# Gating the last four chunks singly, moving the second choices into the next weighing, and three sequences' additions to VectorE

### What is the reference?

```python
h = tokenizer(x)                                   # 5-tap convolution, relu, normalisation by channel
n = layernorm(h)
q, k, v = split(n @ qkv_w + qkv_b)                 # 16 heads of 8
attn = softmax(q . k[13 neighbours] + rpb)         # every token sees 13 neighbours
h = h + (attn . v[13 neighbours]) @ proj_w + proj_b
z = layernorm(h)
probs = softmax(z @ Wg + bg)                       # 8 experts
top2 = two largest of probs
h = h + sum over e in top2: probs[e] * (gelu(z @ W1[e] + b1[e]) @ W2[e] + b2[e])
```

### What does the change do?

- `GATED`: chunks 12 to 15 are each a group of their own (before, 12 and 13 were a pair). GpSimd sends chunk 12 and later ones two iterations after their own, not three.
- The second choices of a group run in the next iteration, between the pieces of the weighing. The slot steps, which stood there, run after the weighing, around the first step of the softmax and the products. The ranks run on TensorE after the spread, ahead of the scores, and are written to bank 5 in place of bank 3.
- GpSimd adds the first sequence of chunk 14 and all before it; VectorE adds the second sequence of chunk 14 and both of chunk 15, each right after its chunk's weighing.

```diff
-GATED = [(c, c + 1) for c in range(0, NC - 2, 2)] + [(NC - 2,), (NC - 1,)]
+ALONE = NC - 4
+GATED = [(c, c + 1) for c in range(0, ALONE, 2)] + [(c,) for c in range(ALONE, NC)]
...
+POOL_ADDS = {c: (0, 1) for c in range(NC)} | {NC - 2: (0,), NC - 1: ()}
...
+        def add_step(eng, c, b, i, semaphore, done):
+
+            if i == 2:
+                eng.wait_ge(semaphore, done + 2)
+            to, other, n = STEPS[i]
+            into, more = (view(pv, C, CT * j + L * b, [CT, n], [1, L]) for j in (to, other))
+            return eng.tensor_tensor(into, into, more, ALU.add)
...
+        STEPS = ((0, 4, 4), (8, 10, 2), (0, 2, 2))
...
             def add_up(c):
 
-                for b in range(CB):
+                for b in POOL_ADDS[c]:
                     pool.wait_ge(s_pv, NG * c + SPB * (b + 1))
...
-                if inside(-3) and c - 3 < NC - 2:
+                if inside(-3) and c - 3 < ALONE:
                     send(c - 3)
-                if inside(-2) and c - 2 >= NC - 2:
+                if inside(-2) and c - 2 >= ALONE:
                     send(c - 2)
...
             def attention(c, par, inside):
                 def between(g):
...
-                    if g in (2, 3) and c - 2 in ENDS_WITH:
-                        ranks(ENDS_WITH[c - 2], g == 2)
...
+                if c - 2 in ENDS_WITH:
+                    ranks(ENDS_WITH[c - 2], c)
                 if inside(1):
                     scores(c + 1)
...
+            def add_up(c):
+                for b in range(CB):
+                    if b not in POOL_ADDS[c]:
+                        dve.wait_ge(s_pv, NG * c + SPB * (b + 1))
+                        for i in range(ADDS):
+                            add_step(dve, c, b, i, s_add_dve, added_by_dve(c, b) - ADDS).then_inc(s_add_dve, 1)
...
             def attention(c, par, inside):
-                def slots_between(g):
-                    if c - 2 in ENDS_WITH and 4 <= g:
-                        for i in ((0,), (1,), (2, 3), (4, 5))[g - 4]:
-                            slot_step(ENDS_WITH[c - 2], i)
+                picked = ENDS_WITH.get(c - 2)
+                gated = ENDS_WITH.get(c - 1)
+
+                def second_picks(g):
+                    if picked is not None and g < 4:
+                        for i in ((1,), (2,), (3, 4), (5, 6))[g]:
+                            gate_pick(picked, 1, i)
 
                 if inside(0):
-                    weigh(c, par, slots_between)
...
+                    weigh(c, par, second_picks)
+                    add_up(c)
...
                 if inside(2):
                     products(c + 2, par, 0)
+                if picked is not None:
+                    slot_step(picked, 0)
+                    slot_step(picked, 1)
                 if inside(1):
                     softmax_less_max(c + 1)
+                if picked is not None:
+                    slot_step(picked, 2)
                 if inside(2):
                     products(c + 2, par, 1)
-                gated = ENDS_WITH.get(c - 1)
+                if picked is not None:
+                    for i in range(3, SLS):
+                        slot_step(picked, i)
...
                 if gated is not None:
-                    gate_pick_all(gated, 0)
+                    first_picks(gated)
                 if inside(1):
                     softmax_lower(c + 1)
-                if gated is not None:
-                    gate_pick_all(gated, 1)
```

More of the change, by code:

```diff
@@ L280, in tower @@
         s_add = sem("s_add")
+        s_add_dve = sem("s_add_dve")
         s_proj = sem("s_proj")
@@ L393, in group_sent, with added_by_pool, added_by_dve @@
                 eng.wait_ge(s_scat[c % 4], ROUTES * (c // 4 + 1))
+        def add_step(eng, c, b, i, semaphore, done):
[4 more added lines that the diff above has]
+            return eng.tensor_tensor(into, into, more, ALU.add)
+        def added_by_pool(c, b):
+            return ADDS * sum((d, e) <= (c, b) for d in range(NC) for e in POOL_ADDS[d])
+        def added_by_dve(c, b):
+            return ADDS * sum((d, e) <= (c, b) for d in range(NC) for e in range(CB) if e not in POOL_ADDS[d])
         def tiles_of(i):
@@ L415, in tower @@
         ACT_HI = (1, 2)
-        ADDS = 3 * CB
+        STEPS = ((0, 4, 4), (8, 10, 2), (0, 2, 2))
+        ADDS = len(STEPS)
         SUMS = (0, 1, 8, 9, 12)
@@ L639, in add_up @@
             def add_up(c):
-                for b in range(CB):
+                for b in POOL_ADDS[c]:
                     pool.wait_ge(s_pv, NG * c + SPB * (b + 1))
[L643 to L647, removed]
+                    for i in range(ADDS):
+                        add_step(pool, c, b, i, s_add, added_by_pool(c, b) - ADDS).then_inc(s_add, 1)
             def last_products(c, par):
@@ L774, in scores @@
                 wait(pe, s_sc, SMS * n)
-                wait(pe, s_slot, SLS * (sum(cs[-1] <= n - 3 for cs in GATED) - 1) + 1)
                 for j0, nj, b in ((0, JA, 2), (JA, JB, 3)):
@@ L794, in spread @@
                     wait(pe, s_pv, NG * c + g - 1)
+                    if g == 0:
+                        wait(pe, s_slot, SLS * (sum(cs[-1] <= c - 3 for cs in GATED) - 1) + 1)
                     if g == 1:
@@ L808, in project @@
                 for b in range(CB):
-                    pe.wait_ge(s_add, ADDS * c + 3 * b + 3)
+                    if b in POOL_ADDS[c]:
+                        pe.wait_ge(s_add, added_by_pool(c, b))
+                    else:
+                        pe.wait_ge(s_add_dve, added_by_dve(c, b))
                     for t in range(2 * b, 2 * b + 2):
@@ L834, in gate_logits, with ranks @@
                 ins.then_inc(s_lg, 1)
-            def ranks(i, first):
+            def ranks(i, c):
                 n = tiles_of(i)
[L839 to L845, removed]
+                pe.wait_ge(s_g, GS * i + GS)
+                wait(pe, s_slot, SLS * i)
+                pe.wait_ge(s_pv, min(NG * c + NG - 1, NG * NC))
+                r = bank[5][0:TT, RANKS:RANKS + n * NE].rearrange("p (t e) -> p t e", t=n)
+                nc.tensor.matmul(r, before[:, :], chosen[:, 0:n, :], start=True, stop=False)
+                for t in range(1, n):
                     nc.tensor.matmul(r[:, t:n, :], ones16[:, :], chosen[:, 0:n - t, :], start=False, stop=False)
-                if not first:
-                    nc.tensor.matmul(r, ones16[:, :], view(counted, TT, 0, [0, n], [1, NE]), start=False, stop=True
-                                     ).then_inc(s_rank, 1)
+                nc.tensor.matmul(r, ones16[:, :], view(counted, TT, 0, [0, n], [1, NE]), start=False, stop=True
+                                 ).then_inc(s_rank, 1)
             def attention(c, par, inside):
@@ L1451, in gate_pick, with first_picks @@
                 ins.then_inc(s_pr if (j, i) == (0, 6) else s_hot if (j, i) == (1, 5) else s_g, 1)
-            def gate_pick_all(group, j):
+            def first_picks(group):
                 for i in range(1, 7):
-                    gate_pick(group, j, i)
+                    gate_pick(group, 0, i)
             def slot_step(group, i):
@@ L1462, in slot_step @@
                     V.tensor_tensor(slot[:, 0:n, :],
-                                    bank[3][0:TT, RANKS:RANKS + n * NE].rearrange("p (t e) -> p t e", t=n),
+                                    bank[5][0:TT, RANKS:RANKS + n * NE].rearrange("p (t e) -> p t e", t=n),
                                     view(region, TT, 0, [0, n], [1, NE]), ALU.add).then_inc(s_slot, 1)
@@ L1486, in attention @@
             def attention(c, par, inside):
-                def slots_between(g):
-                    if c - 2 in ENDS_WITH and 4 <= g:
-                        for i in ((0,), (1,), (2, 3), (4, 5))[g - 4]:
-                            slot_step(ENDS_WITH[c - 2], i)
-                if inside(0):
-                    weigh(c, par, slots_between)
-                elif c - 2 in ENDS_WITH:
-                    for i in range(6):
-                        slot_step(ENDS_WITH[c - 2], i)
+                picked = ENDS_WITH.get(c - 2)
[4 more added lines that the diff above has]
+                            gate_pick(picked, 1, i)
+                if inside(0):
+                    weigh(c, par, second_picks)
+                    add_up(c)
+                else:
+                    for g in range(4):
+                        second_picks(g)
                 if inside(2):
                     products(c + 2, par, 0)
+                if picked is not None:
+                    slot_step(picked, 0)
+                    slot_step(picked, 1)
                 if inside(1):
                     softmax_less_max(c + 1)
+                if picked is not None:
+                    slot_step(picked, 2)
                 if inside(2):
                     products(c + 2, par, 1)
-                gated = ENDS_WITH.get(c - 1)
+                if picked is not None:
+                    for i in range(3, SLS):
+                        slot_step(picked, i)
                 if inside(-1):
```

### What did one profiled run look like?

One profiled execution on the slowest core, in us unless ns is written; L12 is line 12 of the kernel. 1 busy time (PEld: TensorE's weight loads), 2 busy tenths in 40 slices (PEclk: granted clock), 3 DMA queues, 4 the chain that ended last, 5 costly groups with the idle time before them and its releaser, 6 DMA issues.

```text
span 830.2 us, 17245 instructions
## 1 busy us (share of the span) xinstructions
PE 633.5 (76%) x5057; PEld 417.5 (50%) x5058; DVE 635.9 (77%) x1284; ACT 414.7 (50%) x924; POOL 539.1 (65%) x520
## 2 busy tenths in 40 slices
PE   7965568889888889888889873049999999999000
PEld 3543125546535555445555443027877878787000
DVE  4657578898988988988899784238888888888265
ACT  3467435434555344555432333037777777777243
POOL 6468514556967878886887877716777777777200
PEclk9987579999989999998999997569999999999655
DMA  6444100000000000000000151522333333331597
GB/s 188 130 137 152 52 0 1 1 1 3 25 26 27 24 14 17 26 27 26 20 17 17 48 217 39 129 72 80 94 89 87 86 90 93 81 91 36 130 263 205
DMA packets 79301, 59.43 MB, mean 72 GB/s; under 512 B 8638, under 2 KB 73767, under 8 KB 78736
## 3 DMA queue, kind: packets, MB, share of 16 engines
q1 hardware_dynamic: 66800, 41.15, 17.7%
q0 software_dynamic: 10848, 16.81, 6.9%
q10 hardware_dynamic: 1600, 0.81, 0.4%
HBM read 31.80 MB, written 28.30 MB: 72 GB/s over the span
## 4 chain that ended last, share of the span: by engine, by line
PE 45%; DVE 22%; issue 11%; POOL 7%; ACT 7%; SPq 5%; DMA 3%; DVEq 0%; POOLq 0%; ACTq 0%
DVE qk L1326 8%; PE banks L800 5%; DVE chan L1365 5%; PE banks L801 5%; POOL slots L635 4%; PE banks L784 3%; PE banks L917 3%; PE banks L933 3%; PE banks L931 3%; PE banks L918 3%; PE banks L919 3%; PE banks L935 3%; PE banks L755 2%; POOL results L677 2%; SPq L528 2%
## 5 line engine op out<-in xcount | busy, mean ns | idle before, releaser
L647 POOL TENSOR_TENSOR chan<-chan 128x504 f32<-128x504 f32 (+1 forms) x96 | 153.4, 1618 | 83.2 <-DVE chan L1365 80.6
L677 POOL DMA_INDIRECT results<-pool_mem,ids x147 | 154.6, 1052 | 77.2 <-issue 47.0
L1365 DVE TENSOR_TENSOR chan<-banks,v 128x819 f32<-128x819 f32 x128 | 125.9, 1007 | 34.5 <-PE banks L801 32.0
L800 PE MATMUL banks<-p_hi,head_expand 128*128 128x504 f16 (+1 forms) x256 | 96.9, 379 | 55.1 <-issue 47.4
L635 POOL DMA_INDIRECT slots<-xrow,idx x96 | 95.3, 992 | 29.3 <-issue 25.6
L1186 ACT ACTIVATE chan<-banks,cols 128x384 f32<-128x384 f32 x196 | 103.8, 581 | 18.7 <-PE banks L919 7.9
L1589 DVE SCALAR_TENSOR_TENSOR chan<-chan 128x384 f16<-128x384 f32 x196 | 105.2, 557 | 4.5 <-ACT chan L1193 1.0
L1326 DVE TENSOR_TENSOR qk<-banks,k 128x2772 f32<-128x2772 f32 x32 | 97.0, 3035 | 8.1 <-ACT q_copy L1089 8.1
L931 PE MATMUL banks<-qk,chan 128*128 x588 | 102.5, 219 | 0.9 <-DVE chan L1589 0.8
L933 PE MATMUL banks<-qk,chan 128*128 x588 | 102.2, 219 | 0.0
L935 PE MATMUL banks<-qk,chan 128*128 x588 | 102.0, 219 | 0.0
(11 more groups left out here) (217 smaller groups left out, 1418.9 us busy)
## 6 DMA issues: line engine op xcount, KB each, us to landing
pool_mem<-slots SPq DMA_DIRECT2D x49, 198.0 KB
qk<-results SPq DMA_DIRECT2D x32, 252.0 KB
pool_mem<-in_L_ffn_W_dram SPq DMA_DIRECT2D x16, 256.0 KB, 3.0
w_halves<-pool_mem SPq DMA_DIRECT2D x32, 128.0 KB, 2.1
out_dram<-tokens SPq DMA_DIRECT2D x16, 252.0 KB
qk<-in_x_dram SPq DMA_DIRECT2D x15, 256.0 KB, 3.2
qk<-w_halves SPq DMA_DIRECT2D x1, 3072.0 KB, 11.7
results<-pool_mem,ids POOLq DMA_INDIRECT x147
```

Of the source, the lines that this page charges most:

```text
L647: G.tensor_tensor(into, into, more, ALU.add).then_inc(s_add, 1)
L677: pool.indirect_dma_start(out=results, out_offset=bass.IndirectOffsetOnAxis(ap=ids[(u - 2) % 4][:, k:k + 1], axis=0), in_=ys[u % 2][:, k, ...
L800: nc.tensor.matmul(dst, lhsT, p_hi[:, j0:j0 + nj, :], start=True, stop=False)
L1365: V.tensor_tensor(view(pv, C, SUB * g, [CT, KS], [1, SUB]), by_key(4 + 2 * (g % 2)), view(v[par], C, LP * b + SUB * t, [1, KS], [1, SUB]), ...
```

### How long did it take before?

| | before |
|---|---|
| median of 3 runs | 832.72 us (831.55 to 835.12) |
| the profiled execution | 831.94 us |
| its span in the trace | 830.2 us |
| busy: TensorE, VectorE, ScalarE, GpSimd | 633.5, 635.9, 414.7, 539.1 us |
| last product of the last weighing ends | 496.05 us |
| last send issued, landed | 542.64 us, 545.43 us |

### What was expected?

GpSimd was taken to set the end, with its last additions and the sends of chunks 12 to 15. A saving of 10.7 less 2, 2 and 1 is 5.7 us, 832.7 to 827.0 us, range 819.0 to 833.0.

### Faster or slower?

Change in run time: +2.5%.

The changed kernel takes 852.81 us (852.70 to 854.96, 4 runs) beside 832.13 us for the kernel before in the same comparison: a ratio of 1.0249, 95% interval 1.0217 to 1.0280. It is 20.7 us slower. The profiled execution's span is 851.0 us where it was 830.2 us.

A forecast was written before the change was run, and what follows sets the result against it.

The forecast's parts named there:

- One send less at the end: GpSimd's tail: send 12 moves ahead of the last weighing, three sends stay behind it, 10.7 us less; send 13's start counted 0.
- extra gate work: VectorE, iteration 13: one more group, thirteen more gate instructions at 0.24 us, 3 us, of which 2 show.
- VectorE's additions at 2.5 us a sequence: Tail, VectorE: estimated from the weighing's rate; both sequences of chunk 15 take 5.0 us after its last product.
- Second choices at 0.3 us a pair: VectorE, inside the weighing: about half of their 1.42 us shows; 0.3 us on each of six pairs, 2 us.
- The ranks at 1 us in the tail only: Iteration 13: the added group's ranks, now ahead of the scores, hold chunk 15 back by about 1 us.
- the slot steps at nothing: VectorE: slot steps leave the weighing for places nearly as busy; no cost of their own beside the 0.3 us a pair.
- The strongest way to the other side: Second choices and ranks show fully, 2 us on six pairs, 12 us, plus the tail's 3 us: 837 us; slower overall 0.12.

### Why was the prediction wrong?

Main cause of the measured outcome: the last of the six second choices, an addition of two SBUF operands on VectorE, was placed at the moment when GpSimd begins its own additions, and waited for GpSimd's first addition to end. It took 2.31 us in place of 0.23 in seven weighings, and TensorE, left idle meanwhile, came back at about half its clock. With the choices moved one piece earlier, and nothing else, the kernel took 830.2 us in place of 852.8; with GpSimd's first addition shortened from 2.33 to 1.25 us, the wait shortened to 1.25 us and the kernel to 842.2.

- **One send less at the end, 10.7 us: right, and not all of it reached the time.** Three sends follow the last weighing in place of four, and take 31.3 us in place of 41.3; the first of them starts 0.9 us later behind the last product (6.5 us, before 5.6), where I had counted 0, and the last lands 1.7 us later behind its issue (4.15 us, before 2.48). That is the 7.4 us which came back in the tail. The single gates, earlier sends and VectorE's additions alone, on the kernel before, took 825.9 beside 832.3 us, 6.3 us less; the send less 2 us of extra gate work would have been 8.7. That gate work was miscounted: iteration 13 has 11 more softmax and first-choice steps, 2.0 us of VectorE's time, where I wrote thirteen of 3 us. With the gates, sends and additions alone the sends no longer set the start of the expert stage; its tables and padding do.
- **VectorE's additions at 2.5 us a sequence: right.** Two sequences took 4.94 us.
- **Second choices at 0.3 us a pair: the step that failed.** I had written that "inside the weighing about half of that will show", which prices them by their own 1.42 us and asks only whether VectorE has room. I did not ask what GpSimd does at that moment. Their place cost 3.1 us in each such weighing beside the place one piece earlier, 2.08 us of wait and about 1.06 us behind it: TensorE idles for 2.41 us, is granted 0.55 of its clock afterwards, and VectorE waits 0.95 us for the last two pieces. Seven waits are 14.6 us; the move one piece earlier gave 22.6. Whether VectorE has room was a small matter beside this: one piece earlier, a pair of iterations took 50.7 us, and 51.0 with the choices at their old place.
- **The ranks at 1 us in the tail only, the slot steps at nothing: too small.** Ranks ahead of the scores and slot steps behind the weighing cost 5.5 us: with them, and the choices at their old place, the kernel took 831.4 us, without them 825.9. Where the 5.5 us arise is seen only in part. The pairs of iterations hardly differ in the two profiles, 51.0 and 50.9 us: what follows a weighing that carried slot steps takes 14.2 us in place of 12.9, the weighing itself 11.1 in place of 11.9. From iteration 13 to the first read of the expert stage it takes 106.5 us in place of 102.5; the rest of the 5.5 is not located.
- **The strongest way to the other side, 837 us,** named the choices and ranks, at 2 us a pair, and not the wait; the pair became 4.0 us longer.

The trace of the kernel before showed the wait, in its tail. These are two rows of VectorE's timeline, 495 to 505 us, and three of the chain of waits, of the kernel before:

```profile
496.75 1.89 DVE L1403 TENSOR_TENSOR lg<-lg,gm 126x32 f32<-126x32 f32 x1
...
499.36 0.48 DVE L1418 TENSOR_TENSOR pr<-pr,gm 126x32 f32<-126x32 f32 x1
```

```profile
491.38 3.59 POOL chan L647 x2
495.04 4.74 POOL chan L647 x3
499.87 1.23 POOL chan L647
```

A subtraction that takes 0.19 us for the next chunk takes 1.89 here and ends at 498.64 us; a product that takes 0.19 takes 0.48 and ends at 499.84. GpSimd's second sequence ends its three additions at 501.10, and by 2.33, 1.25 and 1.23 us each its first ends near 498.6 and its second near 499.8. The reductions and the reciprocal between them, with one input, took their usual time.

The Trainium skill states this in "SBUF — State Buffer", section "Who interferes with whom": a VectorE instruction with two SBUF inputs contends with a GpSimd instruction that reads SBUF, the two share a pair of ports under an exclusive lock, and the order of issue decides which of them is blocked. The trace agrees: GpSimd's addition began first, and `chosen` took 2.31 us behind an addition of 2.33, 1.25 behind one of 1.25. The products of the weighing, which read one input from a bank of PSUM, keep their 1.006 us beside GpSimd's additions.

### What carries over to other kernels?

Before a small VectorE instruction is moved into a gap, see what GpSimd runs in that gap: with two SBUF inputs it can cost the rest of GpSimd's instruction in place of its own 0.2 us. Such a wait does not appear as idle time; compare one instruction's longest and shortest duration, line by line and shape by shape, also with the kernel before, and look at GpSimd where they differ. The median does not find it where most are slow: `chosen` ran ten times here, 0.19 us at the shortest, 2.31 both at the median and at the longest. A change with two parts is best timed in two parts: here one saved 6.3 us, and the other hid it.

### What did the runs show of the hardware?

The wait works in both directions. In the run with the choices one piece earlier GpSimd's two small copies before a send, together 0.32 us as a rule, took 1.77 and 1.69 us, while VectorE made its additions of two SBUF inputs from 479.05 and from 502.80 us (GpSimd's and VectorE's timelines of that kernel):

```profile
477.42 2.58 POOL L406 TENSOR_TENSOR chan<-chan 128x504 f32<-128x504 f32 x2
479.94 1.77 POOL L646 COPY pool_mem<-result_row 126x4 int32<-126x4 int32 x2
...
502.94 1.69 POOL L646 COPY xrow<-result_row 126x4 int32<-126x4 int32 x2
```

```profile
479.05 3.32 DVE L406 TENSOR_TENSOR chan<-chan 128x1008 f32<-128x1008 f32 x3
```

VectorE's own three additions took 3.32 us there, the first of them begun while GpSimd still added, and 2.52 us where GpSimd made none. Moving additions from GpSimd to VectorE thus makes the two collide in a new place; here it cost VectorE 0.8 us and GpSimd's copies 2.8 us, and what of that reached the end was not measured.

A wait can also be a part of the other's instruction. The slot step `hit`, with two SBUF inputs, took 0.67 us in the six pairs of the changed kernel, in the one looked at while GpSimd's second addition of a sequence ran, and 0.33 us with the choices one piece earlier.
